# A graph layer on one core: eight groups of edges gathered ahead in place of six

## What was changed

Two more groups are gathered ahead, so the node stage has a fourth chunk of that kind, in the fourth accumulator. The groups are now 6 or 7 apart and reach to group 54; before they were 5 apart and reached to group 32. The unrolled part of each engine's edge stage grows with them (EARLY counts pairs of turns, eight groups each; AHEAD_TURNS counts turns of four groups on GpSimd). NODE_CHUNKS, AHEAD and the loads of their indices on ScalarE's queue follow from these numbers.

```diff
-AHEAD_CHUNKS = 3
+AHEAD_CHUNKS = 4
...
-AHEAD_GROUPS = (7, 12, 17, 22, 27, 32)
-AHEAD_TURNS = 9
-EARLY = 6
+AHEAD_GROUPS = (7, 14, 21, 28, 35, 42, 48, 54)
+AHEAD_TURNS = 14
+EARLY = 8
...
             chunk(9, {})
+            chunk(10, {})
             dve.wait_ge(consts, 13)
```

## The program it belongs to

```python
h = relu(layernorm(x))                       # 6250 x 160: 64 scalars, 32 vectors of 3
l0, l1 = h0 @ W_l1_0 * a, h1 * W_l1_1 * a    # linear per node, a = node_vec1
y0, y1 = l0[src], l1[src]                    # gather per edge
w = relu(attr_10 @ W_fc1) @ W_fc2            # 206250 x 192
m0 = w0 * y0 * e0                            # e0, e1 = attr_4[:, :1], attr_4[:, 1:4]
m1 = (w1 * y0)[:, :, None] * e1[:, None, :]
m2 = (w2 * e0)[:, :, None] * y1
m3 = w3 * einsum('eud,ed->eu', y1, e1)
s  = segment_sum(m, dst)                     # to 6250 nodes
out = x + self_products(h) + last_products(s)
```

## The kernel as it stood

| | |
|---|---|
| median of 3 runs | 2082.52 us (2081.02 to 2088.17) |
| span of the profiled execution | 2082.9 us |
| TensorE busy | 1968.0 us, 94% |
| VectorE busy | 1691.9 us, 81% |
| GpSimd busy | 1550.1 us, 74% |
| ScalarE busy | 378.4 us, 18% |
| gathers from the table | 1588, 953 ns each on GpSimd |
| the chain that ended last | GpSimd 27%, issue 23%, DMA 21%, VectorE 16%, TensorE 10% |

### One profiled run, no edit

One profiled execution on the slowest core, in us unless ns is written; L12 is line 12 of the kernel. 1 busy time (PEld: TensorE's weight loads), 2 busy tenths in 40 slices (PEclk: granted clock), 3 DMA queues, 4 the chain that ended last, 5 costly groups with the idle time before them and its releaser, 6 DMA issues.

```text
span 2082.9 us, 42309 instructions
## 1 busy us (share of the span) xinstructions
PE 1968.0 (94%) x11612; PEld 1529.7 (73%) x11612; DVE 1691.9 (81%) x4705; ACT 378.4 (18%) x712; POOL 1550.1 (74%) x1641
## 2 busy tenths in 40 slices
PE   6999999999999999999999999999999999999998
PEld 6877877777777777777777777777777777777776
DVE  6699888888888788888888888888888888888887
ACT  5523221111111111111111111111111111111111
POOL 6577777777777777777777777777777777777775
PEclk9999999999999999999999999999999999999999
DMA  7322233233333333333333333333333333333322
GB/s 190 82 67 68 71 73 74 72 75 74 73 72 74 75 74 72 75 73 73 75 72 74 72 75 73 74 74 73 73 75 74 72 74 74 75 73 74 73 72 63
DMA packets 161495, 158.41 MB, mean 76 GB/s; under 512 B 88434, under 2 KB 133398, under 8 KB 161466
## 3 DMA queue, kind: packets, MB, share of 16 engines
q0 software_dynamic: 77376, 132.17, 25.7%
q1 hardware_dynamic: 82088, 24.49, 5.3%
q10 hardware_dynamic: 2002, 1.44, 0.2%
HBM read 149.93 MB, written 8.03 MB: 76 GB/s over the span
## 4 chain that ended last, share of the span: by engine, by line
POOL 27%; issue 23%; DMA 21%; DVE 16%; PE 10%; POOLq 1%; ACTq 0%; ACT 0%; DVEq 0%; SPq 0%
POOL y L435 27%; DMA y<-table,idx 21%; DVE msg L762 6%; DVE hot L781 5%; DVE dot L756 4%; PE ps_w L1013 3%; PE ps_h L1006 2%; PE ps_s L1058 2%; PE ps_s L1060 2%; PE ps_w L968 1%; DVE dots L751 1%; PE ps_w L969 0%; PE ps_h L946 0%; POOLq L446 0%; DMA idx<-in_src 0%
## 5 line engine op out<-in xcount | busy, mean ns | idle before, releaser
L435 POOL DMA_INDIRECT y<-table,idx x1588 | 1513.0, 953 | 504.9 <-issue 432.0
L1013 PEld LDWEIGHTS ps_w<-w_fc,hr 100*128 100x128 f32 x3224 | 515.1, 190 | 315.4 <-issue 315.4
L1013 PE MATMUL ps_w<-w_fc,hr 100*128 100x192 f32 x3224 | 634.4, 340 | 0.0
L556 ACT ACTIVATE hr<-ps_h 100x512 f32<-100x512 f32 x403 | 240.8, 597 | 1613.3 <-PE ps_h L1006 1613.3
L1058 PE MATMUL ps_s<-hot,msg 128*128 128x128 f32 x3216 | 459.0, 287 | 71.7 <-DVE msg L772 70.4
L1058 PEld LDWEIGHTS ps_s<-hot,msg 128*128 128x128 f32 x3216 | 407.0, 195 | 126.3 <-DVE msg L772 125.8
L751 DVE TENSOR_TENSOR dots<-y,attr_sb 128x384 f32<-128x384 f32 x398 | 221.8, 557 | 279.0 <-DMA y<-table,idx 279.0
L1006 PE MATMUL ps_h<-rad,w_fc 10*100 10x512 f32 x806 | 444.5, 631 | 0.3 <-issue 0.3
L1060 PE MATMUL ps_s<-hot,msg 128*128 128x128 f32 x3216 | 436.9, 280 | 0.0
L1060 PEld LDWEIGHTS ps_s<-hot,msg 128*128 128x128 f32 x3216 | 403.6, 197 | 0.0
L844 DVE TENSOR_TENSOR acc<-acc,ps_s 64x32 f32 (+1 forms) x1612 | 326.0, 202 | 45.0 <-PE ps_s L1060 2.8
(11 more groups left out here) (99 smaller groups left out, 582.8 us busy)
## 6 DMA issues: line engine op xcount, KB each, us to landing
y<-table,idx POOLq DMA_INDIRECT x1588, 2.6
rad<-in_radial SPq DMA_DIRECT2D x202, 40.0 KB
xres<-in_x SPq DMA_DIRECT2D x7, 560.0 KB, 4.8
out<-xres SPq DMA_DIRECT2D x49, 80.0 KB
table<-y SPq DMA_DIRECT2D x6, 560.0 KB, 3.6
idx<-in_src SPq DMA_DIRECT2D x202, 4.0 KB
attr_sb<-in_attr SPq DMA_DIRECT2D x202, 16.0 KB
dst_i<-in_dst ACTq DMA_DIRECT2D x1, 808.0 KB, 7.4
```

The source lines that it names most:

```text
L435: nc.gpsimd.indirect_dma_start(out=y[:, j, t, :], out_offset=None, in_=table, in_offset=bass.IndirectOffsetOnAxis(ap=idx[:, j // HALF, col ...
L556: nc.scalar.activation(hr[:, s, :], ps_h[0:N_RADIAL, s, 0:GE], ACT.Relu, scale=K_RADIAL).then_inc(relu_done, 1)
L1013: ins = nc.tensor.matmul(ps_w[:, s, t, 0:NW], hr[:, s, t * P:(t + 1) * P], w_fc2[:, :], start=True, stop=True)
```

## On the chip

Change in run time: -0.26%.

| | before | after |
|---|---|---|
| median of 12 runs each | 2082.11 us | 2076.61 us (2072.26 to 2079.84) |
| ratio | | 0.9974, 95% interval 0.9966 to 0.9982 |
| span of the profiled execution | 2082.9 us | 2070.5 us |
| gathers from the table | 1588 | 1580 |

The kernel is 5.5 us faster. The two profiled executions are 12.4 us apart, more than twice that: the one after is the fastest of its twelve.

What follows compares the result with a forecast made beforehand. GpSimd's gathers were taken to set the end, so the gain is group 55's earlier start: 324 to about 318.2 us, fourth chunk included, a gain of 6, less some 1 us for the clock. Forecast 2077.5 us, range 2073.5 to 2082.

Steps and rivals of the forecast that it cites:

- GpSimd's gathers set the end at 5.0 us per group from the last skipped group on: Late edge stage: 320 gathers in 400 us, 5.0 us per group, a pace holding from the last group gathered ahead.
- The gain is how much earlier GpSimd reaches group 55: Edge stage: group 55 was to start at about 318.2 us instead of 324, a gain of 6 us.
- The fourth chunk costs 5.2 us that nothing hides, and its index loads half a microsecond: Node stage: four more units delay the messages 5.2 us; two index loads on ScalarE's queue may add half a microsecond.
- The eight gathers from x fit into a wait of 12.4 us: GpSimd in the node stage: eight gathers from x take 10 us, inside its 12.36 us wait for the table.
- Two groups don't bring their 10 us, since GpSimd stays four groups ahead of the messages and is held there up to group 54: Early edge stage: full buffers limit GpSimd; group 55 starts after group 51's messages, 312.5 us at the old message start.
- The clock falls to 0.91 between 300 and 320 us and costs 1 us: Edge stage, 300 to 320 us: TensorE now sets the pace there, so the clock's dip costs some 1 us.
- The strongest way to slower, a half clock through the fourth chunk: Fourth chunk and first groups: half clock makes 5 us 10 or more, ending at 2085 us; slower had chance 0.05.

## Afterwards

### Why the prediction was right

**What was measured, and its cause.** The kernel became 5.5 us faster, 2076.6 us where 2077.5 was forecast. GpSimd gathers each group of edges into one of four buffers of y and can refill a buffer only when VectorE has made the messages of the group four before. The main cause is the spacing. With six groups as before, but seven apart in place of five, and no fourth chunk, the kernel took 2075.8 and 2075.0 us on two chips, 3.1 and 3.5 us less than before on the same chips. With eight groups five apart it was 2.1 us slower than before. With eight groups six or seven apart, the change itself, it was 5.5 us faster in the first measurement and 3.7 us in the second, there no different from the spacing alone. Five apart, GpSimd meets buffers of y that VectorE has not yet read and idles 4.0 us between groups 8 and 33; with eight groups seven apart these waits are 0.1 us together.

**GpSimd's gathers set the end at 5.0 us per group from the last skipped group on.** Right in the main: 320 gathers in 400 us in the late stage, before and after, and from group 100 to the last gather 1517.7 and 1517.9 us. Between groups 55 and 100 the kernel after is slower, though, 227.8 us against 226.4.

**The gain is how much earlier GpSimd reaches group 55.** Right but for those 1.4 us. From group 8 it was forecast to take 208 us (318.2 less a start of group 8 at 104.8 + 5.2) and took 310.63 - 103.14 = 207.5 us; before, it was forecast to take 219.2 and took 325.65 - 104.83 = 220.8 us. (The start of group 55 in the forecast adds up to 312.8 at the old start of the messages and not to the 312.5 written there; that makes its gain 5.5 us in place of 5.8.)

**The fourth chunk costs 5.2 us that nothing hides, and its index loads half a microsecond.** Right for the chunk. Computed and left unused, it made the kernel 6.2 us slower (4.2 to 8.5); in traces that start alike it moves the start of group 8 by some 4 us. The half microsecond for the loads was not measured apart; the first multiplied unit of the node stage came at 16.91 us, against 17.07 before, so the trace shows no delay by them.

**The eight gathers from x fit into a wait of 12.4 us.** In the profile after they did not quite fit, and it cost nothing. The first gather from the table came at 64.5 us, 65.1 before, but the node stage of that profile had started early, and GpSimd no longer waited for the table: it was busy up to 64.4 us with the gathers from x and with clearing the accumulators. With six groups seven apart and the same early start it went on 4.9 us sooner. The rows are the clearing in the kernel after, then the first gather with six groups:

```profile
59.99 4.38 POOL L422 MEMSET acc<- 128x5128 f32 x1
```

```profile
59.64 0.95 POOL L435 DMA_INDIRECT y<-table,idx  x1 [7.52 <-DMA table<-y]
```

These 4.9 us are lost in no way that the end shows: GpSimd still waited 2.47 us for messages ahead of group 8.

**Two groups don't bring their 10 us, since GpSimd stays four groups ahead of the messages and is held there up to group 54.** Borne out at its end, not on the way; this is the weakest step. A gather held by a full buffer starts 0.80 us after the end of the last message product of the group four before it. Group 55 after the change does so: that product ends at 309.83 us, the gather starts at 310.63 us, and it waits 0.32 us more than the usual 0.30. So the limit forecast for group 55, the messages of group 51, is the one that it met (they came 89.5 us after those of group 31, where 90 were forecast), and the second profile of this kernel shows the same wait. But at groups 15, 22, 29, 36, 43 and 49 GpSimd comes 1.7 to 3.7 us behind that product: it is not held there, and has no wait from group 9 to group 54. What the forecast left out is that it runs more slowly than 5.0 us per group. A gather takes 0.98 us on average in this stage in place of 0.946, which makes 5.13 us per group and nearly uses up in seven groups what GpSimd gains at each skip. (The longer gathers are those that start inside certain VectorE instructions; the last section has the rows.) From group 8 to group 100 the 11.9 us less are made up of 10.0 for the eight gathers left out and some 4.7 of waits saved (1.1 of them the pause inside group 34, which no full buffer explains), less 2.9 for longer gathers. Nine apart the buffers leave GpSimd free by 2.7 us and more at every skip; with gathers of the late stage's length 8 us were expected of that, and 2.1 us were measured (0.2 slower to 4.4 faster). Against six groups seven apart the two further groups shorten GpSimd's way from group 8 to group 100 by 6.4 to 7.8 us in place of 10. The chunk takes back 5.2 to 6.2 of them, and side by side the two kernels were not told apart.

**The clock falls to 0.91 between 300 and 320 us and costs 1 us.** Not borne out: in both profiles of the kernel after the clock was at 1.00 there.

**The strongest way to slower, a half clock through the fourth chunk.** It did not come. The chunk's units are 1.3 us apart, as those of the third chunk before; the clock fell behind it, between 80 and 90 us, to 0.66 (0.50 before).

**The size, seen over all.** That 5 was forecast and 5.5 measured is in part luck: up to group 55 GpSimd gained 13.3 us where 11 were forecast, 1.4 us went again by group 100, the chunk took 6.2 where 5.7 were forecast with its index loads, and the 1 us of the clock did not come. The interval of the 5.5 us is 3.7 to 7.1, that of the second measurement 1.9 to 5.8. The term for the interplay of the two parts was not in the prediction: it treated the change as two more groups and found the spacing only as the reason for a small worth. A sum for the spacing alone, 5.0 us, could have been made from the same rows, and would have shown that most of the gain needs no fourth chunk.

### What to carry to other kernels

Where a producer runs a fixed number of buffers ahead of a consumer, work taken off the producer only counts if it does not then stand before a full buffer. Spread what is taken off so that it is used up before the next piece, at spacing = gain of a skip / what the producer loses per step against the consumer, here some 5.0 / (5.13 - 4.4) = 7. That is an estimate from the two paces (VectorE's messages came every 4.4 us up to group 31); of five, seven and nine apart, seven was better than five on both chips, and nine was not told apart from either. Before paying for more of such work (here 5 to 6 us for a chunk ahead of everything), time the better spacing alone.

A difference of 12 us between two profiles need not be the change's. Cut both into the same stretches, from one numbered event to another, and see which of them repeat in a second profile of the same kernel.

### What the runs showed of the hardware

**A gather that starts inside certain VectorE instructions lasts until 0.82 us after their end.** In the kernel after, between 110 and 330 us, one gather in some eleven takes about 1.3 us in place of 0.95; at 117.02, 129.97, 142.90, 155.83 us and on, so at first once in 12.93 us, which is three groups of VectorE's 4.31 us and ten gathers. All but one of them begin just behind the start of the product that makes the weighted windows (L782), the other behind that of the product at L752. Between 600 and 1000 us, where VectorE waits for the gathers, none takes over 0.96 us. The timeline of GpSimd and, below, of VectorE:

```profile
129.97 1.31 POOL L435 DMA_INDIRECT y<-table,idx  x1 [0.30 <-issue]
```

```profile
129.31 0.55 DVE L752 TENSOR_TENSOR dots<-y,attr_sb 128x384 f32<-128x384 f32 x1
129.78 0.68 DVE L782 TENSOR_TENSOR hot<-hot,attr_sb 128x512 f32<-128x512 f32 x1
130.38 0.58 DVE L757 TENSOR_REDUCE dot<-dots 128x128 f32<-128x384 f32 x1
```

This gather ends at 131.28 us, 0.82 us after the product's end at 130.46 us. The same holds in all eight profiles between 105 and 330 us. 180 gathers start inside a VectorE instruction with two inputs in SBUF (over 0.03 us behind its start and 0.2 us before its end), and every one ends 0.80 to 0.84 us after the end of that instruction, be it 0.29, 0.55 or 0.69 us long. 234 start in the same way inside one with at most one input in SBUF (the products that read ps_w, the reduction), and none of them takes over 0.95 us; neither does any of the 96 that start within 0.02 us of the start of one with two. The pattern is shown, no run took a product away. The Trainium skill, "SBUF — State Buffer", section "Who interferes with whom", says that a VectorE instruction with two inputs in SBUF contends with a GpSimd instruction that reads SBUF. A gather reads its indices there, and the traces agree, down to the difference between one input and two.

**The same first matmuls took 0.94 us in some launches and 1.71 in others.** The product that spreads the groups' bases took 0.94 us in the kernel after and 1.71 us with eight groups five apart, both with a granted clock of 1.00 in the table by stretch. The rows are TensorE's product and VectorE's next two units in the kernel after, and then the same with eight groups five apart:

```profile
16.80 0.94 PE L987 MATMUL ps_w<-base_f,ones 1*128 1x404 f32 x2
...
16.91 0.49 DVE L671 TENSOR_TENSOR y<-ps_w,a_sb 128x320 f32<-128x320 f32 x1 [1.47 <-PE ps_w L970]
19.18 0.49 DVE L671 TENSOR_TENSOR y<-ps_w,a_sb 128x320 f32<-128x320 f32 x1 [1.47 <-PE ps_w L970]
```

```profile
17.04 1.71 PE L987 MATMUL ps_w<-base_f,ones 1*128 1x404 f32 x2
...
17.15 0.49 DVE L671 TENSOR_TENSOR y<-ps_w,a_sb 128x320 f32<-128x320 f32 x1 [1.55 <-PE ps_w L970]
21.38 0.49 DVE L671 TENSOR_TENSOR y<-ps_w,a_sb 128x320 f32<-128x320 f32 x1 [3.42 <-PE ps_w L970]
```

Both units start the stage within 0.25 us of each other, and the second is 2.2 us later. Of eight profiles three have it at 19.2 to 19.4 us (the kernel after, six groups nine apart, one of the two with six groups seven apart), and five, the kernel before among them, at 21.2 to 21.5. The end of the node stage moves with it and with falls of the clock between 30 and 50 us (0.83 before, 1.00 after): 72.6 to 78.1 us with three chunks ahead, 77.9 to 82.5 with four. That scatter is as large as the change's effect. It put the start of group 8 after the change 6 to 8 us earlier than the chunk alone would have, and so set the two first profiles 12.4 us apart in place of 5.5. Why a launch starts early or late is open.
